# Engine steps in another order, slot 0's mask from ScalarE, and word sums as all nodes minus picked ones

### What is the reference?

```python
scores = where(A != 0, -arange(N), -inf)
vals, idx = top_k(scores, 25)                 # the 25 lowest-numbered neighbours
feats = where(valid, x[idx], -inf)
agg = feats.max(axis=2)                       # 0 joins in where degree <= 25
agg = where(degree <= 25, maximum(agg, 0), agg)
y = relu(concat([x, agg]) @ W + b)            # W: 512 x 256
out = layernorm(x + y)                        # no scale or shift
```

### What was edited?

In `word_sums` each block takes two matmuls, one with `mask` and one with `picked` (minus one at a picked node), in place of one with `rest`. The codes count down from 64 (`rank_in` and `less_h` hold negative ones), so that slot 0 is the value 64; `codes` is a Relu without a bias. The mask of slot 0 is written by ScalarE (`first_picks`, a Relu with bias -63), one step earlier than it is used; that of slot 1 stays on VectorE (`second_picks`). Each slot has its own tile and semaphore. In VectorE's step the pieces of `extract`, `fold`, the list work and the norm are interleaved; in ScalarE's step all codes follow the signs; in TensorE's step `output` comes first, the two halves of `flip` lie between the chunks of `picks`, and all four ranks follow chunk 2. The matmul of `output` waits for the new semaphore `y_read` in place of `residual_done`.

```diff
-            then(pool.memset(rank_in[:], 1.0))
+            then(pool.memset(rank_in[:], -1.0))
             select(rank_in[:], [[1, P]], ALU.is_ge, 0.0, cm=-1)
-            select(rank_in[:], [[-1, P]], ALU.not_equal, SPAN, cm=1)
-            for ap, value in ((ones_h[:], 1.0), (code_bias[:], -SPAN),
+            select(rank_in[:], [[-1, P]], ALU.not_equal, CODE, cm=1)
+            for ap, value in ((ones_h[:], 1.0), (less_h[:], -1.0), (first_bias[:], 1.0 - CODE),
                               (zeros[:], 0.0), (eps_sb[:], EPS)):
...
-            def rests(one):
+            def picked_already(one):
                 done(dve, code_done[NQ - 1], one.t)
-                dve.tensor_scalar(rest[:], code[:, one.p % 2, :, :], float(L), None, ALU.is_ge).then_inc(rest_done, 1)
-
-            def picks(three):
+                dve.tensor_scalar(picked[:], code[:, one.p % 2, :, :], CODE - L + 0.5, -1.0, ALU.is_gt,
+                                  ALU.mult).then_inc(picked_done, 1)
+
+            def second_picks(three):
                 done(dve, chunk_free[NCH - 1], three.t, 1)
-                for q in range(L):
-                    last = dve.tensor_scalar(pick[:, q, :, :], code[:, three.p % 2, :, :], float(q), None, ALU.is_equal)
-                    if q < L - 1:
-                        then(last)
-                last.then_inc(pick_done, 1)
-                fresh()
-
...
+                done(dve, code_done[NQ - 1], three.t)
+                dve.tensor_scalar(pick[1][:], code[:, three.p % 2, :, :], CODE - 1.0, None,
+                                  ALU.is_equal).then_inc(pick_done[1], 1)
...
+            def top_words(two, h):
+                u = two.p % U
+                free(dve.tensor_reduce(n_rest[:, h, u:u + 1], ps_words[h][:, :, WORDS], AX_X, ALU.add))
+                return free(dve.max(out=most[:, 8 * h:8 * h + 8], in_=ps_words[h][:, :, 0:WORDS]))
...
+            def meet(three, c):
+
+                k = len(ROWS_OF[c])
+                done(dve, chunk_done[c], three.t)
+                arrived(three, c)
+                return free(dve.tensor_tensor(chunks[c][:, 0:k, :], chunks[c][:, 0:k, :],
+                                              rows[:, three.p % 2, ROWS_OF[c].start:ROWS_OF[c].stop, :], ALU.max))
+
+            def first_chunk(three):
+                far = rows[:, three.p % 2, 0:4, :]
                 done(dve, chunk_done[0], three.t)
+                arrived(three, 0)
                 dve.tensor_tensor(far, chunks[0][:], far, ALU.max).then_inc(chunk_free[0], 1)
+
+            def next_chunk(three, c, met):
+                far = rows[:, three.p % 2, 0:4, :]
+                done(dve, chunk_free[c - 1], three.t)
                 after(met)
+                dve.tensor_tensor(far, chunks[c][:], far, ALU.max).then_inc(chunk_free[c], 1)
+
...
+            def step(g, p, half):
+                one, two, three, six, seven, nine, ten = (lagged(g, p, half, k) for k in (1, 2, 3, 6, 7, 9, 10))
+                of = listed(g, p, half, 24)
+                if of:
+                    list_residual(of)
+                if six and six.p % U == 0:
+                    flags(six)
+                if two:
+                    done(dve, words_sum, two.t)
+                    top_words(two, 0)
+                if three:
+                    first_chunk(three)
+                if two:
+                    both = top_words(two, 1)
+                if three:
+                    second_picks(three)
+                if two:
+                    after(both)
+                    dve.sem_inc(words_read, 1)
+                    first = free(dve.max(out=most_in[:, 0:8], in_=most[:]))
+                if three:
+                    met = meet(three, 1)
+                if two:
+                    after(first)
+                    replaced = free(dve.match_replace(out=most_left[:], in_to_replace=most_in[:, 0:8], in_values=most[:],
+                                                      imm_value=0.0))
+                if ten:
+                    inverted = scale_of(ten)
+                if three:
+                    next_chunk(three, 1, met)
+                if two:
+                    after(replaced)
+                    second = free(dve.max(out=most_in[:, 8:16], in_=most_left[:]))
+                if ten:
+                    after(inverted)
+                    shift_of(ten)
+                if two:
+                    u = two.p % U
+                    after(second)
+                    free(dve.tensor_scalar(absent[:], most_in[:, 0:G], 0.0, None, ALU.is_equal, ALU.add,
+                                           accum_out=n_absent[:, u:u + 1]))
+                    then(dve.tensor_scalar(most_in[:, 0:G], most_in[:, 0:G], float(N), node_end[:, bass.ds(two.g, 1)],
+                                           ALU.min, ALU.subtract))
+                    dve.scalar_tensor_tensor(out=idx[:, two.p % 2, :], in0=absent[:], scalar=FOUND, in1=most_in[:, 0:G],
+                                             op0=ALU.mult, op1=ALU.subtract).then_inc(idx_ready, 1)
+                list_work(g, p, half)
+                if three:
+                    met = meet(three, 2)
+                if nine:
+                    residual(nine)
+                if three:
+                    next_chunk(three, 2, met)
+                if nine:
+                    counted = statistics(nine)
+                if one:
+                    picked_already(one)
+                if nine:
+                    after(counted)
+                    moments(nine)
+                if three:
+                    finish(three, halve(three))
+                if six and six.p % U == 0:
+                    spots(six)
+                if seven and seven.p % U == 0:
+                    list_add(seven)
+                after(n)
+                fresh()
+                if seven and seven.p % U == 0:
+                    review(seven)
...
-                    done(act, pick_done, one.t, 2)
-                act.activation(code[:, b, 4 * q:4 * q + 4, :], ps_group[q][:], ACT.Identity,
-                               bias=code_bias[:, 0:1]).then_inc(code_done[q], 1)
+                    done(act, pick_done[1], one.t, 2)
+                act.activation(code[:, b, 4 * q:4 * q + 4, :], ps_group[q][:], ACT.Relu).then_inc(code_done[q], 1)
+
+            def first_picks(two):
+                done(act, chunk_done[1], two.t, 1)
+                done(act, code_done[NQ - 1], two.t)
+                act.activation(pick[0][:], code[:, two.p % 2, :, :], ACT.Relu,
+                               bias=first_bias[:, 0:1]).then_inc(pick_done[0], 1)
...
-                split = three and three.p % 2 == 0 and not (isinstance(three.g, int) and three.g == B - 1)
+                now, one, two, three, eight, nine, ten = (lagged(g, p, half, k) for k in (0, 1, 2, 3, 8, 9, 10))
                 if one:
                     masks(one)
                 if now:
                     signs(now)
-                if split:
+                if one:
+                    for q in range(NQ):
+                        codes(one, q)
+                if three and three.p % 2 == 0 and not (isinstance(three.g, int) and three.g == B - 1):
                     part(three)
-                if nine:
-                    deviation(nine)
-                if one:
-                    codes(one, 0)
-                    codes(one, 1)
-                if ten:
-                    normalise(ten)
-                if one:
-                    codes(one, 2)
-                    codes(one, 3)
                 if eight:
                     columns(eight)
                 of = listed(g, p, half, 22)
...
                 of = listed(g, p, half, 24)
                 if of:
                     list_deviation(of)
+                if ten:
+                    normalise(ten)
+                if nine:
+                    deviation(nine)
+                if two:
+                    first_picks(two)
...
-                    last = pe.matmul(ps_group[q][:, to, :], ones_h[:], mask[:, 4 * q + of, :],
+                    last = pe.matmul(ps_group[q][:, to, :], less_h[:], mask[:, 4 * q + of, :],
...
-                done(pe, rest_done, two.t)
+                done(pe, picked_done, two.t)
...
-                    last = pe.matmul(ps_words[c // 8][:, c % 8 // 2, :], rest[:, c, :], value_of[:, c, :],
-                                     start=(c % 2 == 0), stop=(c % 2 == 1))
+                    pe.matmul(ps_words[c // 8][:, c % 8 // 2, :], mask[:, c, :], value_of[:, c, :],
+                              start=(c % 2 == 0), stop=False)
+                    last = pe.matmul(ps_words[c // 8][:, c % 8 // 2, :], picked[:, c, :], value_of[:, c, :],
+                                     start=False, stop=(c % 2 == 1))
...
+                if nine:
+                    output(nine, listed(g, p, half, 24))
                 if two:
```

(162 more changed lines are left out.)

18 lines of the change are left out of this document (removed).

### What did one profiled run look like?

One profiled execution on the slowest core, in us unless ns is written; L12 is line 12 of the kernel. 1 busy time (PEld: TensorE's weight loads), 2 busy tenths in 40 slices (PEclk: granted clock), 3 DMA queues, 4 the chain that ended last, 5 costly groups with the idle time before them and its releaser, 6 DMA issues.

```text
span 3270.2 us, 46540 instructions
## 1 busy us (share of the span) xinstructions
PE 2116.9 (65%) x16105; PEld 1925.5 (59%) x16232; DVE 2230.7 (68%) x4602; ACT 1336.3 (41%) x1618; POOL 1734.6 (53%) x1594
## 2 busy tenths in 40 slices
PE   5676766677666676567665676666666667666672
PEld 4666755566555665556655665556665656555561
DVE  5667676666777667776677666677666776666675
ACT  4444444344343443444433444344443444334421
POOL 6545545465455564555645565455644555445553
PEclk9878877787777787777877787778777778777786
DMA  4222232233232332323223332223232233222321
GB/s 140 96 95 76 91 106 89 92 105 105 74 109 91 99 103 70 105 91 109 93 70 109 98 105 84 90 87 112 92 97 83 89 107 111 79 85 68 104 65 55
DMA packets 146590, 304.85 MB, mean 93 GB/s; under 512 B 41519, under 2 KB 99684, under 8 KB 129015
## 3 DMA queue, kind: packets, MB, share of 16 engines
q1 hardware_dynamic: 73264, 185.23, 16.5%
q0 software_dynamic: 72960, 115.52, 12.0%
HBM read 371.85 MB, written 17.83 MB: 119 GB/s over the span
## 4 chain that ended last, share of the span: by engine, by line
PE 43%; DVE 39%; issue 16%; DVEq 1%; POOL 1%; ACT 0%; DMA 0%; POOLq 0%
PE ps_pick L1013 20%; PE ps_y L1039 12%; DVE pick L535 5%; DVE most L547 5%; PE ps_work L962 4%; DVE rows L599 3%; DVE ps_pick L588 3%; DVE rows L602 3%; DVE ps_pick L603 2%; DVE list_top L711 2%; DVE ps_pick L596 2%; PE ps_work L976 2%; DVE list_adj L718 2%; DVE ps_pick L605 2%; DVE rest L530 1%
## 5 line engine op out<-in xcount | busy, mean ns | idle before, releaser
L388 POOL DMA_INDIRECT rows<-in_x_dram,idx x1280 | 1375.7, 1075 | 1033.9 <-DVE idx L566 668.0
L1013 PE MATMUL ps_pick<-xp,pick 128*128 128x256 f32 x8192 | 1132.4, 291 | 7.8 <-DVE pick L535 6.7
L1013 PEld LDWEIGHTS ps_pick<-xp,pick 128*128 128x128 f32 x8192 | 1037.0, 194 | 24.7 <-DVE pick L535 7.5
L962 PE MATMUL ps_work<-ident_h,sign_sb 128*128 128x128 bf16 x2048 | 236.0, 286 | 812.9 <-DVEq L549 797.0
L962 PEld LDWEIGHTS ps_work<-ident_h,sign_sb 128*128 128x128 bf16 x2048 | 187.4, 130 | 837.1 <-issue 837.1
L851 ACT COPY mask<-ps_work 128x1024 bf16<-128x1024 bf16 x256 | 257.8, 1008 | 658.9 <-PE ps_work L962 658.9
L868 ACT ACTIVATE rows<-zeros 128x2560 f32<-128x2560 f32 x128 | 298.9, 2336 | 521.3 <-DVE agg L607 521.3
L1039 PE MATMUL ps_y<-w_sb,hT 128*128 128x256 f32 x1024 | 421.9, 585 | 0.0
L861 ACT ACTIVATE code<-ps_work,code_bias 128x512 bf16<-128x512 f32 x512 | 328.1, 684 | 186.3 <-PE ps_work L976 185.5
L535 DVE TENSOR_SCALAR pick<-code 128x2048 fp32r<-128x2048 bf16 x256 | 315.8, 1234 | 84.5 <-issue 72.3
L615 DVE SCALAR_TENSOR_TENSOR z<-ps_y,x_sb 128x256 f32<-128x256 f32 x128 | 54.4, 425 | 466.4 <-PE ps_y L1039 465.9
(11 more groups left out here) (134 smaller groups left out, 2725.7 us busy)
## 6 DMA issues: line engine op xcount, KB each, us to landing
adj_sb<-in_adj_dram SPq DMA_DIRECT2D x128, 1024.0 KB
rows<-in_x_dram,idx POOLq DMA_INDIRECT x1280, 2.5
x_sb<-in_x_dram SPq DMA_DIRECT2D x128, 128.0 KB, 5.3
out_dram<-res SPq DMA_DIRECT2D x128, 128.0 KB
x_piece<-in_x_dram SPq DMA_DIRECT2D x56, 256.0 KB, 5.1
list_rows<-in_x_dram,list_idx POOLq DMA_INDIRECT x200, 2.9
list_rows<-in_x_dram SPq DMA_DIRECT2D x1, 2048.0 KB, 8.2
w_sb<-in_L_gnn_W_dram SPq DMA_DIRECT2D x1, 512.0 KB, 8.9
```

The lines of the kernel that those rows point to most:

```text
L388: pool.indirect_dma_start(out=rows[:, b, k, :], out_offset=None, in_=x_rows, in_offset=bass.IndirectOffsetOnAxis(ap=idx[:, b, k:k + 1], ax ...
L962: last = pe.transpose(ps_mask[h][:, k, :], sign_sb[:, c * P:(c + 1) * P], ident_h[:])
L1013: last = pe.matmul(ps_pick[c % 2][:, o, :], pick[:, q, k, :], xp[:, three.half, k, part, :], start=(k == blocks[0] and part == 0), stop=(k ...
```

### How long did it take before?

| what | value |
|---|---|
| time, median of 3 runs | 3268.69 us (3268.04 to 3273.04) |
| the profiled execution's own time | 3271.77 us |
| its span | 3270.2 us |
| mean granted TensorE clock | 0.779 of full speed |
| TensorE matmul busy (PE) | 2116.9 us, 65% |
| TensorE weight load busy (PEld) | 1925.5 us, 59% |
| VectorE busy (DVE) | 2230.7 us, 68% |
| ScalarE busy (ACT) | 1336.3 us, 41% |
| GpSimd busy (POOL) | 1734.6 us, 53% |
| chain that ended last | PE 43%, DVE 39%, issue 16% |

### Faster or slower?

Faster: a run takes 14.8% less time than it did.

The kernel now takes 2784.09 us (median of 4 runs, 2776.77 to 2789.36) against 3268.36 us, a ratio of 0.8515, 95% interval 0.8491 to 0.8539. The profiled execution has a span of 2787.8 us and a mean granted clock of 0.912, against 0.779.

What follows compares the result with a forecast made beforehand. The prediction took the repeated step, a path around TensorE and VectorE in turn, as the bound: 21.6 - 5.5 - 1.5 + 1.2 + 2.5, about 18.3, plus 2.7 gives 21.0 us; 127 steps and some 150 us of ends give 2820, leaned to 2840, range 2650 to 3060.

Steps and rivals of the forecast that it cites:

- The wait of 5.5 us at the flip goes: TensorE's 5.5 us idle wait before the flip's second half, until VectorE reads the words, was to go from each plain step.
- The slow clock goes, 1.5 us of the dense layer a step: After that wait the clock is at 0.52; most of this was to go, an estimated 1.5 us of the dense layer.
- The words cost 1.2 us more: On TensorE, 16 added word matmuls were to add about 1.2 us to a plain step.
- A wait of 2.5 us around the codes: Masks, signs and codes in one piece on ScalarE between second flip and ranks were to cost 2.5 us of waiting.
- 18.3 us a plain step, 2.7 us for list work, reviews and late gathers: Plain step of about 18.3 us, plus 2.7 us kept for list work, reviews and late gathers: 21.0 us a step.
- The late gathers: In every second step the gather starts behind the later piece copy; within the 2.7 us a step kept for extras.
- The reviews: List work and reviews, 3 us a step before, were to be partly absorbed by VectorE's slack; words still wait sometimes.
- The lean from 2820 up to 2840 us: The steps and ends summed to 2820 us for the kernel; the forecast leaned a little higher, to 2840 us.
- The other side: Codes gap slows the clock, some 4 us a step, and late gathers stall folds: 3330 us; chance of slower 0.06.

### Why was the prediction right, and where its reasons were not?

The forecast was 2840 us in a range of 2650 to 3060, and 2784 us were measured.

**The cause.** The gain of 484 us is, for the most part, that TensorE and VectorE now work at the same time where they had worked in turn. Their busy times together (1.00 would be strictly in turn with no gap) were 1.33 times the span before, (2116.9 + 2230.7) / 3270.2, and are 1.47 times the span after, (2162.5 + 1936.8) / 2787.8. It took several changes together. With only TensorE's step reordered the kernel took 3265.25 us against 3272.13 us before, and the factor stayed at 1.33. With VectorE's write of the remaining nodes moved behind chunk 2's folds besides, it took 3177.19 us, at 1.36. With slot 0's mask also in a tile and with a semaphore of its own and written one step ahead, by VectorE itself, it took 2885.03 us, at 1.48. The whole new order with the old arithmetic took 2843.92 us, and with the new arithmetic 2784.09 us. In the old order the new arithmetic, which also makes slot 0's mask one step ahead, took 3167.53 us, at 1.37: neither TensorE's order nor the early mask brings the gain alone.

**The wait of 5.5 us at the flip goes.** Before, the second half of the flip waited in each step until VectorE had read the words of the last tile. The forecast was that this wait goes, and it did: 797.0 us of it in all became 35.2 us. The reason given was that the dense layer and the words now stand where VectorE is folding, with 1.2 us of mask writing off VectorE. This is the step that failed as an explanation. With TensorE's new order alone the wait only moved: chunk 0 of the picks waited 592.8 us for the two masks that VectorE writes after the last fold, and VectorE 525.5 us for the codes. The forecast named the mask by its length; its worth is that it is ready early. Having it a step ahead, and slot 1's awaited only where it is used, still on VectorE, brought 292 us, while giving it to ScalarE, together with the rest of the new arithmetic, brought 105 us in the old order and 60 us in the new one.

**The slow clock goes, 1.5 us of the dense layer a step.** The dense layer fell by (421.9 - 292.6) / 128, 1.0 us, and the flips by 0.6 us. Together this is 1.6 us: right in sum, but a third of it is not the dense layer's. Before, the second half of the flip and the dense layer came after the long wait and ran at a granted clock of 0.50 to 0.52, the lower of its two levels, and the dense layer took 2.8 to 3.6 us in 124 of 128 steps. Now it takes 1.9 us, at 1.00, in 96 of them, and still 2.4 to 3.6 us in the other 32. The Trainium skill, "TensorE: Matmul & The Clock Gate", section on the HAM clock gate, says that the low clock is the default and activity releases it; the traces agree, with TensorE busy for 78% of the span at a mean clock of 0.912, against 65% at 0.779 before. The clock is a part of the gain and not its main cause. Keeping TensorE busy through the wait with useless matmuls, in the old order, raised the mean clock to 0.897 and took 3213.31 us, 59 us less than before; the kernel with TensorE's order and the early mask took 2885.03 us at a lower clock, 0.875.

**The words cost 1.2 us more.** 32 word matmuls a step in place of 16 were priced at 1.2 us. The 32 follow each other from 1515.81 to 1517.78 us, 2.0 us at full clock; 16 took 1.1 us, from 1557.54 to 1558.63 us in the kernel before. So it is 0.9 us, and in the steps looked at VectorE is still finishing the fold meanwhile.

**A wait of 2.5 us around the codes.** The forecast took it that TensorE has little to do while ScalarE writes masks, signs and codes in one piece. This is the term that was too large. The ranks wait for codes for 83.2 us in all and the transposes behind them for 34.2 us, 0.9 us a step. TensorE has work there: chunk 2's 16 matmuls, 2.1 us, stand between the second half of the flip and the ranks. A code without a bias is also shorter, 593 ns and not the 684 ns of the Identity with a bias tile, but that is not the reason: in the new order with the old arithmetic, where a code takes 683 ns, the ranks wait for 90.1 us and the transposes for 36.5 us. The Trainium skill, "ScalarE: Activation LUTs", section "What ACT_TABLE_LOAD costs", puts a bias operand at about 93 ns an instruction; the traces agree, with 91 ns.

**18.3 us a plain step, 2.7 us for list work, reviews and late gathers.** The sum of 21.0 us a step is close to the 20.8 us measured, and part of that is luck. With the sizes above the terms give 21.6 - 5.5 - 1.6 + 0.9 + 0.9, 16.3 us, 2.0 us less than forecast, so what is left to the measured mean is 4.5 us and not 2.7 us. No class of plain steps of 18.3 us can be picked out either: the steps take from 14.7 to 30.3 us, with a median of 20.6 us. The late gathers that the prediction named are there, as 192.2 and 56.1 us of waits of VectorE for gathered rows, 1.9 us a step. The reviews, which it named too, leave VectorE idle for 101.3 us ahead of the words, 0.8 us a step. Another part it did not name: the dense layer waits 157.9 us in all, 1.2 us a step, until VectorE has read the result of the one before. The lean from 2820 up to 2840 us was the wrong way.

**The other side.** The strongest way to a slower kernel was that the gap on TensorE around the codes drops the clock for the last chunk, the dense layer and the words. In the short step from 1500.6 us on the clock stays at 1.00: TensorE is busy for 3.69 of the 4.30 us from 1506.0 to 1510.3 us. But it does happen. From 1651.50 to 1656.20 us TensorE is busy for 2.43 of 4.70 us, with a wait of 1.87 us for a code in it, and the last chunk then takes 3.65 us at a granted clock of 0.53, where it takes 2.1 us at 1.00; the dense layer behind it takes 1.9 us again. So it costs 1.5 us in such a step and not the 4 us that the prediction gave it.

**What stays open.** How much of the 60 us by which the new arithmetic helps in the new order is the shorter code and how much the mask on ScalarE was not tried apart; VectorE's busy share is 73% without it and 69% with it. How much of the 292 us comes from chunk 0 no longer waiting for slot 1's mask was not tried apart either; by the length of that mask it is some 150 us at most, an estimate. Whether the write of the remaining nodes has to move for the early mask to pay was not tried.

### What carries over to other kernels?

When two engines work in turn, look for everything that the second one needs from the first at the point to which its work is moved. If one of these inputs is made only at the end of the first engine's step, reordering moves the wait and gains next to nothing (0.2% here). Making that input a step ahead, in a buffer of its own, and waiting for each input only where it is used, is what pays (292 us here for no instruction less). A busy share tells little of this: VectorE was at 68% before and is at 69% after. Price an instruction that leaves a chain by what waits for its result and not by its own length.

### What did the runs show of the hardware that was not expected?

Half the granted clock does not cost a factor of two in every group of matmuls. Eight matmuls of the dense layer (128 x 256, f32) take 1.9 us at a granted clock of 1.00 and 3.5 us at 0.52, a factor of 1.9. Sixteen matmuls of the picks take 2.1 us at 1.00 and 3.8 us at 0.50, a factor of 1.8. Eight transposes by matmul take 0.62 us at 1.00 and 1.0 us at 0.50, a factor of 1.6. Forty useless matmuls a step, 633 us of TensorE's time in all, did not slow the picks, which took 1114.2 us in that kernel and 1132.4 us before.
